# One graph-attention kernel on eight cores: the fifth block of u scaled and split on GpSimd, five loads of q instead of eight, two slots for act_t

**Profile.** One profiled execution on the slowest core, in us unless ns is written; L12 is line 12 of the kernel. 1 busy time (PEld: TensorE's weight loads), 2 busy tenths in 40 slices (PEclk: granted clock), 3 DMA queues, 4 the chain that ended last, 5 costly groups with the idle time before them and its releaser, 6 DMA issues.

```text
span 358.8 us, 9541 instructions; the slowest of 8 cores (356.4 to 358.8 us)
## 1 busy us (share of the span) xinstructions
PE 337.8 (94%) x3729; PEld 284.5 (79%) x3729; DVE 287.8 (80%) x660; ACT 315.3 (88%) x563; POOL 299.9 (84%) x259
## 2 busy tenths in 40 slices
PE   6756999999999999999999999999999999999995
PEld 2234798878888887888889787888988787898994
DVE  2879788888988888888988888898988887878511
ACT  1676999999999999999999999999999999979623
POOL 2663998999998998999999998999999899969601
PEclk9987999999999999999999999999999999999999
DMA  3755864737568484747558474838656460413031
GB/s 83 285 91 160 133 151 99 138 116 153 143 110 203 73 214 70 146 126 138 166 85 226 74 146 124 154 126 124 184 83 170 69 126 2 101 34 55 8 61 58
DMA packets 29134, 43.11 MB, mean 120 GB/s; under 512 B 3232, under 2 KB 21024, under 8 KB 29088
## 3 DMA queue, kind: packets, MB, share of 16 engines
q0 software_dynamic: 4320, 15.73, 28.6%
q1 hardware_dynamic: 24624, 26.68, 25.5%
q10 hardware_dynamic: 144, 0.09, 0.1%
HBM read 16.40 MB, written 26.08 MB: 118 GB/s over the span
## 4 chain that ended last, share of the span: by engine, by line
PE 86%; DVE 3%; DMA 3%; POOL 2%; ACT 2%; issue 2%; SPq 1%; POOLq 0%; DVEq 0%
PE zpsums L394 25%; PE energy L363 14%; PE zpsums L390 10%; PE zpsums L392 9%; PE zpsums L391 9%; PE bank_a L457 4%; PE bank_a L449 2%; PE bank_b L439 2%; PE bank_b L440 2%; PE bank_b L441 2%; PE bank_a L450 2%; PE bank_a L451 2%; DMA q_sta<-q_kept 2%; DMA first_sb<-in_first 1%; PE bank_b L416 1%
## 5 line engine op out<-in xcount | busy, mean ns | idle before, releaser
L587 DVE TENSOR_SCALAR_CACHE_REDUCE energy<-energy,nbeta 128x1024 f32<-128x1024 f32 x126 | 161.6, 1283 | 21.7 <-PE energy L363 21.7
L994 POOL TENSOR_TENSOR prob_pair<-wide,prob_pair 128x1024 bf16<-128x1024 f32 x75 | 159.4, 2138 | 9.6 <-ACT prob_pair L812 6.8
L390 PE MATMUL zpsums<-ut_hi,prob_pair 128*128 128x129 f16 x595 | 108.9, 222 | 2.8 <-issue 2.7
L391 PE MATMUL zpsums<-ut_lo,prob_pair 128*128 128x129 bf16 x595 | 108.9, 219 | 0.0
L392 PE MATMUL zpsums<-ut_hi,prob_pair 128*128 128x129 f16 x595 | 108.9, 220 | 0.0
L394 PEld LDWEIGHTS zpsums<-ut,prob 128*128 128x128 f32 x762 | 100.5, 191 | 9.9
L394 PE MATMUL zpsums<-ut,prob 128*128 128x129 f32 x762 | 108.3, 277 | 0.0
L800 ACT ACTIVATE wide<-energy,nbias_up 128x1024 f32<-128x1024 f32 x75 | 83.5, 1113 | 7.1 <-DVE nbias_up L592 6.0
L363 PE MATMUL energy<-q_mov,q_sta 128*128 128x512 f16 x252 | 75.8, 384 | 6.8 <-ACT prob L800 2.8
L812 ACT ACTIVATE prob_pair<-wide 128x1024 f16<-128x1024 f32 x60 | 63.6, 1060 | 0.1
L390 PEld LDWEIGHTS zpsums<-ut_hi,prob_pair 128*128 128x128 f16 x595 | 57.9, 97 | 6.2 <-issue 4.5
(11 more groups left out here) (168 smaller groups left out, 518.4 us busy)
## 6 DMA issues: line engine op xcount, KB each, us to landing
x_sb<-in_x SPq DMA_DIRECT2D x15, 512.0 KB, 5.7
out_y<-x_sb SPq DMA_DIRECT2D x15, 512.0 KB, 6.5
out_y<-hid POOLq DMA_DIRECT2D x15, 512.0 KB, 5.7
out_y<-act_t POOLq DMA_DIRECT2D x15, 512.0 KB, 5.9
q_mov<-q_kept SPq DMA_DIRECT2D x60, 64.0 KB, 4.0
q_sta<-q_kept SPq DMA_DIRECT2D x60, 64.0 KB, 3.7
q_kept<-q_parts SPq DMA_DIRECT2D x15, 128.0 KB, 2.4
x_sb<-in_x SPq DMA_DIRECT2D x2, 256.0 KB, 5.1
```

What stands on the lines that cost most here:

```text
L390: pe.matmul(z, hi, ut_hi[:, b % 2, n, :], start=(n == first), stop=False)
L391: pe.matmul(z, hi, ut_lo[:, b % 2, n, :], start=False, stop=False)
L587: lowest = dve.tensor_scalar(e_block(b, k)[:, :], e_block(b, k)[:, :], nbeta[:, :], None, ALU.mult, ALU.min, accum_out=nbias[:, k:k + 1])
L994: pool.tensor_tensor(prob_lo(b, n), wide[:, n, :], prob_hi(b, n), ALU.subtract).then_inc(pool_lo_done, 1)
```

**Old kernel.**

| what | value |
|---|---|
| time, median of 3 runs | 361.39 us (361.39 to 361.9) |
| time of the profiled execution | 360.57 us |
| its span on the slowest core | 358.8 us (cores: 356.4 to 358.8) |
| PE busy | 337.8 us (94%) |
| ACT busy | 315.3 us (88%) |
| POOL busy | 299.9 us (84%) |
| DVE busy | 287.8 us (80%) |
| chain that ended last | PE 86%; DVE 3%; DMA 3%; POOL 2%; ACT 2%; issue 2% |

**Reference program.**

```python
h = jnp.maximum(_layernorm(x, axis=-1), 0.0)
x_q = jnp.einsum('dc,bcn->bnd', wq, h)
x_k = jnp.einsum('dc,bcn->bdn', wq, h)
energy = jnp.einsum('bnd,bdm->bnm', x_q, x_k)
attn = jax.nn.softmax(energy, axis=-1)
attn = attn / (EPS + attn.sum(axis=1, keepdims=True))
x_v = jnp.einsum('dc,bcn->bdn', wv, h) + bv[None, :, None]
x_r = jnp.einsum('bdn,bnm->bdm', x_v, attn)
t = jnp.einsum('dc,bcn->bdn', wt, h - x_r) + bt[None, :, None]
...                      # batch norm by stored mean and variance, gamma, beta
return x + h + jax.nn.relu(t)
```

**Change tried.** The loads of q become five: one load fills 64 partitions with both parts of q in alternating order, and two loads fill 32 partitions each with a stride of two. The inverse row sum is multiplied by 2^15 on VectorE, so that ut carries the factor and the splitting needs no scale. `scale_u` of the second half is two instructions for GpSimd, the fifth block first, with a semaphore of its own; ScalarE makes the fifth block's high part before `hidden_high`, and its low part is made by GpSimd (`low_fifth_ut`), no longer by VectorE. act_t has two slots, so that `relu` waits for the output DMA of two samples back; that DMA is issued one round later, behind `low_fifth_ut` at the beginning of GpSimd's round.

```diff
@@ -96,7 +96,7 @@
         ut_hi = sb("ut_hi", [P, 2, SPLIT, W], F16)
         ut_lo = sb("ut_lo", [P, 2, SPLIT, W], BF16)
         zt = sb("zt", [P, 2, T, P])
-        act_t = sb("act_t", [P, 2, HALF])
+        act_t = sb("act_t", [P, 2, 2, HALF])
         nbias = sb("nbias", [P, T])
         rowsum = sb("rowsum", [P, 2, T])
         nbias_up = sb("nbias_up", [P, SPLIT])
...
@@ -305,15 +307,20 @@
                 kept = q_kept[b % 2]
                 sp.wait_ge(split_done, b)
                 if b >= 3:
-                    sp.wait_ge(q_moved, 8 * 16 * (b - 2))
+                    sp.wait_ge(q_moved, 5 * 16 * (b - 2))
                 sp.dma_start(kept.rearrange("j d a n -> (j d) a n"), q_parts[:, b % 2, :, :]).then_inc(q_stored, 16)
                 if b >= 3:
                     sp.wait_ge(energy_done, T * (b - 1))
                 sp.wait_ge(q_stored, 16 * b)
-                for tile, parts in ((q_mov, (0, 0, 1, 1)), (q_sta, (0, 1, 0, 1))):
-                    for group, part in enumerate(parts):
-                        sp.dma_start(tile[group * D:(group + 1) * D, b % 2, :].rearrange("d (j n) -> d j n", j=4),
-                                     kept[:, :, part, :].rearrange("j d n -> d j n")).then_inc(q_moved, 16)
+                def load(rows, source):
+                    sp.dma_start(rows[:, b % 2, :].rearrange("d (j n) -> d j n", j=4), source).then_inc(q_moved, 16)
+
+                both = kept.rearrange("j d a n -> (d a) j n")
+                load(q_sta[0:2 * D], both)
+                load(q_mov[0:2 * D], both)
+                load(q_sta[2 * D:P], both)
+                for part in range(2):
+                    load(q_mov[2 * D + 1 - part:P:2], kept[:, :, part, :].rearrange("j d n -> d j n"))
 
             def copy_x(b):
                 sp.wait_ge(x_in[b % SLOTS], 16 * (b // SLOTS + 1))
@@ -350,7 +357,7 @@
             def energies(b, k):
 
                 if b and k == 0:
-                    pe.wait_ge(q_moved, 8 * 16 * b)
+                    pe.wait_ge(q_moved, 5 * 16 * b)
                 elif k == 0:
                     pe.wait_ge(mov_done, 2)
                     pe.wait_ge(sta_done, 2)
@@ -383,7 +390,7 @@
                     if split(b, n):
                         if m == 0 and n % HB == 0:
                             pe.wait_ge(ut_hi_done, PARTS * (b - 1) + n // HB + 1)
-                            pe.wait_ge(ut_lo_done, PARTS * (b - 1) + n // HB + 1)
+                            pe.wait_ge(fifth_lo_done if n else ut_lo_done, b)
                         if m == 0:
                             pe.wait_ge(*lo_written(b, n))
                         hi, lo = prob_hi(b, n)[:, cols], prob_lo(b, n)[:, cols]
@@ -609,13 +616,15 @@
             def invert_rowsum(b, g):
                 blocks = slice(g * HB, (g + 1) * HB)
                 dve.wait_ge(prob_done, T * b + (g + 1) * HB)
-                if b and g:
-
-                    plain = rowsum[:, b % 2, SPLIT:T]
-                    dve.tensor_scalar(plain, plain, 2.0 ** -SHIFT, None, ALU.mult).then_inc(down_done, 1)
-                    dve.wait_ge(down_done, b)
-                dve.reciprocal(ut[:, b % 2, blocks, P:W], rowsum[:, b % 2, blocks].rearrange("p (t a) -> p t a", a=1)
-                               ).then_inc(inv_done, 1)
+                inverse = ut[:, b % 2, blocks, P:W]
+                sums = rowsum[:, b % 2, blocks].rearrange("p (t a) -> p t a", a=1)
+                if b == 0:
+                    dve.reciprocal(inverse, sums).then_inc(inv_done, 1)
+                else:
+
+                    dve.reciprocal(inverse, sums).then_inc(row_inv_done, 1)
+                    dve.wait_ge(row_inv_done, 2 * (b - 1) + g + 1)
+                    dve.tensor_scalar(inverse, inverse, 2.0 ** SHIFT, None, ALU.mult).then_inc(inv_done, 1)
 
             def add_c(b, g):
                 dve.wait_ge(u_done, 2 * b + g + 1)
@@ -628,11 +637,10 @@
                                          c_scaled[:, None, :].to_broadcast([P, HB, P]),
                                          ALU.mult, ALU.add).then_inc(u_raw_done, 1)
 
-            def low_ut(b, g):
-                blocks = split_half(g)
-                dve.wait_ge(ut_hi_done, PARTS * (b - 1) + g + 1)
-                dve.scalar_tensor_tensor(ut_lo[:, b % 2, blocks, :], ut[:, b % 2, blocks, :], 2.0 ** SHIFT,
-                                         ut_hi[:, b % 2, blocks, :], ALU.mult, ALU.subtract).then_inc(ut_lo_done, 1)
+            def low_ut(b):
+                dve.wait_ge(ut_hi_done, PARTS * (b - 1) + 1)
+                dve.tensor_tensor(ut_lo[:, b % 2, 0:HB, :], ut[:, b % 2, 0:HB, :], ut_hi[:, b % 2, 0:HB, :],
+                                  ALU.subtract).then_inc(ut_lo_done, 1)
 
             def limit_u():
                 dve.wait_ge(limit_ready, 1)
@@ -742,10 +750,9 @@
                     both_stats(c + 2)
                 if has(c - 2):
                     invert_rowsum(c - 1, 1)
-                    low_ut(c - 1, 0)
+                    low_ut(c - 1)
                 row_max(c, 0)
                 if has(c - 2):
-                    low_ut(c - 1, 1)
                     invert_colsum(c - 2, T - 2)
                 row_max(c, 1)
                 row_max(c, 2)
@@ -767,8 +774,7 @@
 
 
             invert_rowsum(LAST, 1)
-            low_ut(LAST, 0)
-            low_ut(LAST, 1)
+            low_ut(LAST)
             invert_colsum(LAST - 1, T - 2)
             for m in range(0, T - 2, 2):
                 invert_colsum(LAST, m)
@@ -783,7 +789,7 @@
                 part = slice(HALF + i * QUARTER, HALF + (i + 1) * QUARTER)
                 dve.wait_ge(relu_done, 2 * LAST + 2 + i)
                 dve.wait_ge(xh_done, 1)
-                dve.tensor_tensor(last_y[:, part], last_y[:, part], act_t[:, 1, i * QUARTER:(i + 1) * QUARTER],
+                dve.tensor_tensor(last_y[:, part], last_y[:, part], act_t[:, LAST % 2, 1, i * QUARTER:(i + 1) * QUARTER],
                                   ALU.add).then_inc(last_y_done, 1)
 
         @block.scalar
@@ -813,9 +819,9 @@
 
             def high_ut(b, g):
                 blocks = split_half(g)
-                act.wait_ge(ut_done, 2 * b + g + 1)
-                act.activation(ut_hi[:, b % 2, blocks, :], ut[:, b % 2, blocks, :], ACT.Copy,
-                               scale=2.0 ** SHIFT).then_inc(ut_hi_done, 1)
+                act.wait_ge(*((fifth_ut_done, b) if g else (ut_done, 2 * b + 1)))
+                act.activation(ut_hi[:, b % 2, blocks, :], ut[:, b % 2, blocks, :],
+                               ACT.Copy).then_inc(ut_hi_done, 1)
 
             def hidden_f32(b):
                 act.wait_ge(norm_done, b + 1)
@@ -842,9 +848,9 @@
                 act.wait_ge(t_done, 2 * b + g + 1)
                 if (b, g) == (0, 0):
                     act.wait_ge(setup_pool, WT_PARTS_DONE)
-                if b:
-                    act.wait_ge(y_out[(b - 1) % SLOTS], 16 * ((b - 1) // SLOTS + 1))
-                act.activation(act_t[:, g, :], bank_a[:, :], ACT.Relu, bias=bias[:, :],
+                if b >= 2:
+                    act.wait_ge(y_out[(b - 2) % SLOTS], 16 * ((b - 2) // SLOTS + 1))
+                act.activation(act_t[:, b % 2, g, :], bank_a[:, :], ACT.Relu, bias=bias[:, :],
                                scale=t_scale[:, :]).then_inc(relu_done, 1)
 
             def scale_z(b, m):
@@ -887,9 +893,10 @@
             for c in range(1, B):
                 if has(c + 1):
                     hidden_f32(c + 1)
-                    hidden_high(c + 1)
                 if has(c - 2):
                     high_ut(c - 1, 1)
+                if has(c + 1):
+                    hidden_high(c + 1)
                 softmax(c, 0)
                 if has(c - 2):
                     scale_z(c - 2, T - 2)
@@ -932,8 +939,8 @@
             def last_relu(i):
                 bank, cols = last_t[i]
                 act.wait_ge(t_done, 2 * LAST + 2 + i)
-                act.wait_ge(y_out[(LAST - 1) % SLOTS], 16 * ((LAST - 1) // SLOTS + 1))
-                act.activation(act_t[:, 1, i * QUARTER:(i + 1) * QUARTER], bank[:, cols], ACT.Relu, bias=bias[:, :],
+                act.wait_ge(y_out[(LAST - 2) % SLOTS], 16 * ((LAST - 2) // SLOTS + 1))
+                act.activation(act_t[:, LAST % 2, 1, i * QUARTER:(i + 1) * QUARTER], bank[:, cols], ACT.Relu, bias=bias[:, :],
                                scale=t_scale[:, :]).then_inc(relu_done, 1)
 
             last_scale(0)
@@ -981,9 +988,20 @@
 
                 pool.wait_ge(inv_done, 2 * b + g + 1)
                 pool.wait_ge(u_raw_done, 2 * b + g + 1)
-                blocks = slice(g * HB, (g + 1) * HB)
-                pool.tensor_tensor(ut[:, b % 2, blocks, 0:P], u_raw[:, blocks, :],
-                                   ut[:, b % 2, blocks, P:W].to_broadcast([P, HB, P]), ALU.mult).then_inc(ut_done, 1)
+                def scale(first, end):
+                    return pool.tensor_tensor(ut[:, b % 2, first:end, 0:P], u_raw[:, first:end, :],
```

(26 more changed lines are left out.)

**Predicted.** The prediction took TensorE to bound the steady state. It summed 2.7 us (fifth block) and 0.9 plus about 1 us (q) to 4.6 us, less 1.2 us of new waits: 361.4 - 3.4 = 358.0 us, range 355.9 to 361.2.

**Effect.** The edit cost 2.4% of the run time.

The changed kernel takes 370.27 us (median of 4 runs, 369.57 to 370.78) against 361.64 us for the kernel before in the same comparison (4 runs, 361.39 to 362.8): a ratio of 1.0236, 95% interval 1.0217 to 1.0254. It is slower by 2.4%, on every core: the cores' spans are 365.7 to 368.4 us, where they were 356.4 to 358.8 us.

A forecast was written before the change was run, and what follows sets the result against it.

The forecast's parts named there:

- The prices: GpSimd gets some 0.6 us more per round on 18.69 us; hid's low parts come about 1.1 us later, still in time.
- The strongest way to the other side: Later hid_lo makes TensorE wait 0.4 us in each of 14 rounds, delaying GpSimd's next scaling alike: 363 us; chance slower 0.13.
- The wait before the fifth block: TensorE's 0.27 us per round before the fifth block's first product goes away: 2.7 us less over ten rounds.
- The loads of q: Five loads issue in about 2.6 us, not 4.23; two short waits (0.9 us) and about 1 us of 3.3 go.
- The engines with little slack: GpSimd and ScalarE then have little slack, so about 1.2 us of the 4.6 us gain returns as new waits.

**Why the prediction was wrong.**

It forecast 358.0 us (355.9 to 361.2), faster than the 361.64 us of the kernel before; measured were 370.27 us. The main cause is one instruction that the sum did not hold: VectorE's plain multiplication of four inverse row sums per partition in the first half of a sample. In the trace of the changed kernel it begins inside GpSimd's 2.13 us subtraction and ends with it, 1.78 us in place of the 0.17 us that it takes when GpSimd is idle, and VectorE's row extreme, ScalarE's exponential and TensorE's next energy wait behind it. With this multiplication alone taken out of the changed kernel it took 356.09 us, 14.2 us less; in its accumulating form, which took 0.16 us, the kernel took 356.39 us; and added alone to the kernel before it made that 381.45 us in place of 361.29 us.

Point by point:

- **The prices.** The prediction counted as prices only GpSimd's added 0.6 us per round and the low parts of hid, which GpSimd then makes later, and gave VectorE no price. This is the step that failed: the new multiplication on VectorE stood in the sum at nothing, and its removal alone measured 14.2 us. GpSimd's price was right: its scaling and subtraction take 1.57 + 0.41 us where the scaling took 1.41 us, 0.57 us more. But the multiplication in the first half is a new instruction that had no counterpart before, on an engine that is busy 80% and that I did not look at. The trace of the kernel before held the warning, which I passed over: its multiplication of three row sums per partition, in the second half, had a mean of 594 ns between 120 and 240 us, while the one instance that met no GpSimd instruction, the last of the run, took 169 ns. One of the long ones ran from 195.52 to 196.10 us, and GpSimd's subtraction ended at 196.07 us.
- **The strongest way to the other side.** It was that hid's low parts come too late for TensorE, 0.4 us in each round. They do come later, but after the start only weight loads wait for them in the changed kernel, 0.3 us at most, and in the kernel without the multiplication not even those do. The loss came from elsewhere.
- **The wait before the fifth block, 2.7 us less.** It went away, as forecast: TensorE's idle time there is 2.7 to 3.4 us on each of the eight cores before and nothing on any after. Its worth was set too low, because the profile counts it from the recorded ends of products that overlap: by the starts of the products the wait is 0.44 us in an undisturbed round and 4.9 us in all (mean of the eight cores). Half of its reason was misread: VectorE's low part of the fifth block stood not only behind a row extreme, it also took 1.15 us itself, beside a subtraction on GpSimd; the two of its 15 instances that met no GpSimd instruction took 0.29 us. On GpSimd itself it takes 0.41 us.
- **The loads of q, 1.9 us less.** This was wrong. Five loads do not cost SyncE 5/8 of the time of eight: they take 0.6 us each in place of 0.43 us, in all 3.2 us in place of 4.2 us (medians). And the store ahead of them lands 3.9 us after its issue in place of 2.4 us (medians). Beside it runs the transfer that adds hid, which GpSimd now issues 2.4 us ahead of the store and no longer 3.7 us; that this is the reason was not tried. The weight loads' waits for q, mean of the eight cores, went from 4.2 us to 5.5 us in the kernel without the multiplication.
- **The engines with little slack, 1.2 us back.** Without the multiplication no such wait shows: GpSimd and ScalarE run at 19.6 us of 20 and TensorE is busy for 20.00 us of 20 where it does not wait for q.

With that one instruction out, the rest of the change gives 361.29 - 356.09 = 5.2 us, 1.4%. An undisturbed round goes from 20.34 us to 19.89 us, and all but 0.01 us of that is the wait before the fifth block; against it stand the longer waits for q. The mean of the eight cores' spans fell by 4.4 us (357.6 to 353.2 us) where the wait less the added waits for q would give about 4.9 - 1.3 = 3.6 us; for the rest the runs name no cause. That 356.09 us lies inside the forecast range is in part luck: one gain was larger than its term, and the other did not come.

**What to carry to other kernels.**

Where VectorE and GpSimd work at once, price a small VectorE instruction by its form and by what GpSimd does at that moment, not by its size: look for groups whose mean is several times their least time, and compare their ends with GpSimd's. A factor that can ride on an instruction that exists (a scale of a copy, a scalar of a subtraction) needs no further instruction that could be held up, and where one is needed, another form may cost a tenth: here 0.16 us in place of 1.78 us. And judge a change of several parts by taking one part out: here 5.2 us of gain lay under 14.2 us of loss.

**What the runs showed of the hardware.**

- A plain multiplication of 128x4 float32 elements in SBUF on VectorE took 0.17 us while GpSimd was idle; when it began inside GpSimd's 2.13 us subtraction it lasted to that one's end, up to 2.0 us; a reciprocal of the same size (0.17 us), the multiplication with an accumulator (0.16 us) and one of 128x1 elements (0.15 us) were not held up inside the same kind of subtraction.
- The subtraction of 128x129 elements with two inputs in SBUF on VectorE took 0.29 us in the two instances of the kernel before that met no GpSimd instruction. The other 13 began inside a GpSimd subtraction, ended 0.15 us after it and took 0.93 to 1.16 us. The Trainium skill, page "SBUF — State Buffer", section "Who interferes with whom", says that a VectorE instruction with two SBUF inputs contends with a GpSimd instruction that reads SBUF; the trace agrees by these times, but no run here isolates it.
- SyncE took 0.6 us to issue a load of 64 partitions, as much for one of 32 partitions with a stride of two (1.26 us for two), and 0.43 us (median) for one of 32 partitions that follow one another (1.79 us for four in one round).
